# Attention of a macaron block on one core: the first quad prepared sequence by sequence, later units' splits moved into the first attention step

## The chip, the cores and the metric

One core of a Trainium2 chip. The metric is device time in microseconds of one execution, the median of the runs shown; less is better.

## What is computed

Eight sequences of 256 tokens of width 128 pass through an expert layer, an attention layer and again the expert layer, each in front of a layer norm and added to its input:

```
x = x + 0.5 * ffn(layernorm(x))
x = x + attn(layernorm(x))
x = x + 0.5 * ffn(layernorm(x))

attn: xn = x * rsqrt(mean(x*x) + 1e-6) * norm_w
      q, k, v = xn @ Wq.T + bq, xn @ Wk.T + bk, xn @ Wv.T + bv      (16 heads of 8)
      out = softmax(causal(q k^T / sqrt(8))) v
      return xn + out @ Wo.T + bo
ffn:  token goes to the one of 8 experts with the largest gate probability,
      relu(x W1 + b1) W2 + b2, times that probability
```

## The kernel before

The 2048 tokens are 16 tiles of 128. The program has five instruction streams written out by hand, one for each engine: TensorE (pe), VectorE (dve), ScalarE (act), GpSimd (pool) and SyncE (sp), which issues most DMAs. Each stream runs strictly in its written order; between streams there are semaphores, and wait_ge holds the whole stream of its engine.

The program has these stages: the first expert layer in tokens sorted by expert, which scatters its result to x_d in DRAM; the reload of x (four DMAs of four tiles each, x_ld); the preparation of attention; eight attention steps, one for each sequence; the second expert layer.

The preparation works in quads of four tiles, that is two sequences. For quad q: ln_stats (dve), ln_scale (pool), ln_bias and ln_apply (dve and act, two tiles each), quad_turn (pe, transposes to bank 0 or 1), quad_copy (act, to xnT), quad_qk (pe, q and k for 512 tokens, L1225), quad_v (pe, L1232), the v bias (dve, L944), and then q and k are each split into three bf16 parts: quad_split1 (act, L648), the rest (dve, quad_rest, L949), quad_split2 (act, L654), and quad_split3 (dve, L956 to L958), which also repeats two parts by copies. spl is a ring of three quads. split_stores (sp, L364 and L365) writes a sequence's six-fold stack to sp_d in DRAM by four DMAs of 192 KB, and stack_load (sp, L376) reads a half of the heads back into qz and ks by four DMAs of 96 KB. All four DMAs of both sequences of a quad signal q_std[q], and the loads wait for 128 of it. residual (pool, L492 to L496) adds the normalised input to x, three operations per quad.

An attention step b has two halves (of the heads) with six units each. In each unit TensorE computes scores_k of sequence b (L1280, L1286), from which act takes exp (L671), pool masks (L533) and TensorE multiplies by v (pv, L1303, L1306), and also scores_q of sequence b + 1 (mask matrix L1253 or L1261, products L1256 or L1265), of which dve takes row maxima (max_unit, L968, L972). The maxima of a half of the heads go through max_split (pool, five operations, L511 to L519), turn_max (pe, L1314), max_copy (act, L678) and max_rows (sp, L381), a DMA that puts them as three more rows under the stack; scores_k of that half waits for it. The scores_q of sequence 0 have no step to lie in: TensorE does them between the preparation and step 0.

So the order on SP in front of the steps is: stores of sequences 0 and 1, all loads of 0, stores of 2 and 3, all loads of 1, max_rows(0, 0, 0), stores of 4 and 5, and stores of 6 and 7 in the halves of step 0.

Of the kernel before, what the change touches and what calls it, by code (L numbers as in the profile page):

```python
# [27 lines left out]
ALU = mybir.AluOpType  # L28
# [3 lines left out]
P = 128  # L32
D = 128
# [21 lines left out]
CNT_BANK = (2, 3)  # L55
LATE_UNITS = [(0, 4), (4, 8), (8, 12), (12, 14), (14, 16)]
# [41 lines left out]
def build(nc, x_in, wqkvo, cols_in, rows_in, w_gate, experts_in, const_in, out):  # L98
    ctx = ExitStack()
    with ctx:  # L100
# [142 lines left out]
        e_xs = [sems(f"tile_loaded{f}_", RING) for f in range(2)]  # L243
# [18 lines left out]
        q_s1 = sem("quad_split1")  # L262
        q_r = sem("quad_split1_rest")
        q_s2 = sem("quad_split2")
        q_spl = sem("quad_split3")
        q_std = sems("quad_splits_stored", NQ)
# [34 lines left out]
        def units(n):  # L301
            return LATE_UNITS if n == 2 else [(4 * q, 4 * q + 4) for q in range(NQ)]

# [6 lines left out]
        def _(sp):  # L310
# [23 lines left out]
            def tile_loads(f):  # L334
# [5 lines left out]
                for t in range(NS):  # L340
                    if t >= RING:
                        sp.wait_ge(e_st[f][(t - RING) % OUT], 16 * ((t - RING) // OUT + 1))
                    sp.dma_start(xs_sb[:, t % RING, :], disp_d[f][bass.ds(rows_[t % 4], P), :]
                                 ).then_inc(e_xs[f][t % RING], 16)
# [7 lines left out]
            def split_stores(*seqs):  # L352


                for b in seqs:
                    q = b // 2
                    sp.wait_ge(q_spl, q + 1)
                    toks = slice(b % 2 * T, (b % 2 + 1) * T)
                    for t, first, last in ((0, spl[:, q % SPL, 0:1, 0, toks].broadcast_to((P, 3, T)),
# [4 lines left out]
                        sp.dma_start(dst[:, 0:3, :], first).then_inc(q_std[q], 16)  # L364
                        sp.dma_start(dst[:, 3:6, :], last).then_inc(q_std[q], 16)  # L365

            def stack_load(b, k, half):

                r0 = b * (2 * t_rows) if isinstance(b, int) else sp.snap(b * (2 * t_rows))
# [1097 lines left out]
```

## Time and profile before

| | |
|---|---|
| runs | 353.55, 354.95, 354.32 us; median 354.32 |
| the profiled execution | 352.22 us, of which the span is 350.5 |
| busy share of the span | PE 72%, DVE 64%, POOL 51%, ACT 40% |
| mean granted TensorE clock | 0.885 |

Busy shares are of the whole span. Times in the trace count from the start of the span. PE busy says how long matmuls were under way, not how well they used the array. The granted clock is 1.00 at 2.4 GHz and 0.50 at 1.2 GHz.

### The profile page before, as it was taken

Reading aid. Unit: us, or ns where it says so; the run is one execution under the profiler, and the core shown is the slowest. Engines: PE = TensorE matmul, PEld = TensorE weight load, DVE = VectorE, ACT = ScalarE, POOL = GpSimd, SP = SyncE. Lnnn points to the kernel's source line nnn. Section 1 sums busy time; section 2 is a strip of 40 time slices with the busy share of each in tenths; the row PEclk is TensorE's granted clock in tenths of the full one; section 3 lists DMA queues with packets and bytes.
Section 4 is the critical chain, followed back from the end, with each engine's and each line's share of the span. In section 5 each row is a group of like instructions: output and inputs, shape, how many; then the busy total and the mean of one; then the engine's idle time right before and its main releaser. Section 6 shows DMA issues by size and latency. Waiting matters only on the chain.

```text
span 350.5 us, 7325 instructions
## 1 busy us (share of the span) xinstructions
PE 253.5 (72%) x2094; PEld 184.7 (53%) x2094; DVE 225.2 (64%) x691; ACT 139.9 (40%) x330; POOL 177.3 (51%) x304
## 2 busy tenths in 40 slices
PE   0660099999318557699999999999776305999980
PEld 0650089999314333345555555554543305999970
DVE  5885048887365887467676677676764471888760
ACT  3410034444114640266666657677431101444420
POOL 7757405454546741246665565556447640354452
PEclk9999999999957995599999999999965555999996
DMA  7957232332040636744222122110001264033300
GB/s 207 411 200 226 95 104 72 106 90 83 6 120 0 180 106 207 228 141 137 62 68 61 46 62 69 57 48 4 2 32 64 87 182 122 25 100 106 104 20 1
DMA packets 34753, 35.40 MB, mean 101 GB/s; under 512 B 3964, under 2 KB 28673, under 8 KB 34720
## 3 DMA queue, kind: packets, MB, share of 16 engines
q1 hardware_dynamic: 29984, 27.07, 25.5%
q0 software_dynamic: 3008, 6.34, 5.5%
q10 hardware_dynamic: 1728, 1.59, 1.6%
q8 instruction: 16, 0.26, 0.3%
q14 instruction: 17, 0.14, 0.2%
HBM read 20.05 MB, written 15.65 MB: 102 GB/s over the span
## 4 chain that ended last, share of the span: by engine, by line
PE 52%; POOL 13%; DMA 9%; issue 8%; DVE 7%; SPq 7%; ACT 1%; POOLq 0%; DVEq 0%; ACTq 0%
PE bank L1167 12%; PE bank L1178 10%; POOL disp_d L455 6%; PE bank L1280 5%; PE bank L1306 4%; SPq L376 3%; PE bank L1256 3%; PE bank L1303 3%; DMA xs_sb<-disp_d 2%; POOL rs L447 2%; PE bank L1286 2%; DMA disp_d<-row,slot 2%; PE bank L1253 2%; PE bank L1322 2%; PE bank L1159 2%
## 5 line engine op out<-in xcount | busy, mean ns | idle before, releaser
L671 ACT ACTIVATE pT<-bank 128x512 f32<-128x512 f32 x96 | 57.3, 597 | 49.8 <-PE bank L1280 26.5
L968 DVE TENSOR_REDUCE mh<-bank 128x2 f32<-128x512 f32 x64 | 44.1, 689 | 16.4 <-PE bank L1256 15.9
L533 POOL TENSOR_SCALAR_AFFINE_SELECT pT<-pT 128x512 f32<-128x512 f32 x64 | 40.6, 635 | 27.3 <-ACT pT L671 26.8
L1167 PE MATMUL bank<-xsT,ew 128*128 128x128 f32 x368 | 51.6, 286 | 0.1
L1178 PE MATMUL bank<-experts,hT 128*128 x368 | 48.7, 276 | 0.0
L1167 PEld LDWEIGHTS bank<-xsT,ew 128*128 128x128 f32 x368 | 47.5, 202 | 0.6 <-issue 0.3
L862 DVE TENSOR_SCALAR hT<-bank,ew 128x128 f32<-128x128 f32 x92 | 28.0, 346 | 27.8 <-PE bank L1167 26.7
L1178 PEld LDWEIGHTS bank<-experts,hT 128*128 128x128 f32 x368 | 44.8, 192 | 0.3 <-issue 0.3
L609 ACT ACTIVATE hT<-bank,ew 128x128 f32<-128x128 f32 x92 | 28.7, 363 | 32.8 <-PE bank L1167 32.8
L455 POOL DMA_INDIRECT disp_d<-row,slot x32 | 31.6, 988 | 18.7 <-issue 8.3
L463 POOL DMA_INDIRECT out<-ys_sb,xs_sb x23 | 22.5, 980 | 33.3 <-DVE ys_sb L886 32.7
L463 POOL DMA_INDIRECT x_d<-ys_sb,xs_sb x23 | 22.7, 986 | 31.9 <-DVE ys_sb L886 29.4
L1159 PE MATMUL bank<-cst,xs_sb 128*128 128x128 f32 x46 | 13.8, 300 | 31.7 <-DMA xs_sb<-disp_d 31.7
L972 DVE TENSOR_REDUCE mh<-bank 128x4 f32<-128x512 f32 x32 | 22.2, 693 | 18.5 <-PE bank L1265 18.4
L603 ACT COPY xsT<-bank 128x128 f32<-128x128 f32 x46 | 12.2, 265 | 51.5 <-PE bank L1159 51.5
L1280 PE MATMUL bank<-qz,ks 99*128 99x512 bf16 x64 | 25.8, 403 | 2.8 <-DMA qz<-mT 2.8
L1256 PE MATMUL bank<-ks,qz 96*128 96x256 bf16 x128 | 27.2, 297 | 0.0
L1159 PEld LDWEIGHTS bank<-cst,xs_sb 128*128 128x128 f32 x46 | 6.9, 150 | 32.9 <-DMA xs_sb<-disp_d 32.7
L870 DVE TENSOR_SCALAR ew<-experts 128x644 f32 x46 | 22.7, 500 | 2.3 <-issue 1.7
L1253 PE MATMUL bank<-cb 128*128 128x256 bf16 x64 | 19.0, 296 | 3.8 <-DMA ks<-sp_d 2.5
L1306 PE MATMUL bank<-pT,va 128*32 128x256 f32 x256 | 21.5, 409 | 0.0
L878 DVE TENSOR_TENSOR yb<-bank,ew 128x128 f32<-128x128 f32 x46 | 13.4, 292 | 12.4 <-PE bank L1178 12.4
(126 smaller groups left out, 446.1 us busy)
## 6 DMA issues: line engine op xcount, KB each, us to landing
sp_d<-spl SPq DMA_DIRECT2D x32, 192.0 KB, 2.9
xs_sb<-disp_d SPq DMA_DIRECT2D x46, 129.0 KB, 2.2
experts<-in_experts SPq DMA_DIRECT2D x8, 578.0 KB, 8.8
qz<-sp_d SPq DMA_DIRECT2D x32, 96.0 KB
ks<-sp_d SPq DMA_DIRECT2D x32, 96.0 KB
disp_d<-pad ACTq DMA_DIRECT2D x12, 129.0 KB, 3.5
row<-in_x SPq DMA_DIRECT2D x4, 256.0 KB, 4.0
row<-x_d SPq DMA_DIRECT2D x4, 256.0 KB, 3.8
```

The costliest lines, as they stand in the source:

```text
L455: pool.indirect_dma_start(disp_d[f][:, :], bass.IndirectOffsetOnAxis(ap=slot[:, t:t + 1], axis=0), row[:, t, :], None).then_inc(d_tok[f], 16)
L463: pool.indirect_dma_start(target[:, :], bass.IndirectOffsetOnAxis(ap=xs_sb[:, t % RING, ID:ID + 1].bitcast(U32), axis=0), ys_sb[:, t % OUT ...
L533: pool.affine_select(out=p_, in_=p_, pattern=[[0, 4], [1, P]], compare_op=ALU.is_ge, fill=0.0, base=0, channel_multiplier=-1).then_inc(a_p ...
L609: mm = act.activation(hT[:, par, c, :], bank[2 + 2 * par][:, c * P:(c + 1) * P], ACT.Relu, bias=ew[:, k, HID + c:HID + c + 1])
L671: act.activation(pT[:, u, :], bank[2 + u % 2][:, :], ACT.Exp, scale=SCALE).then_inc(a_e, 1)
L862: i1 = dve.tensor_scalar(hT[:, par, c, :], bank[3 + 2 * par][:, (c - 2) * P:(c - 1) * P], ew[:, k, HID + c:HID + c + 1], 0.0, ALU.add, ALU ...
L968: dve.tensor_reduce(mh[:, half, 1, :, 2 * pp + w], bank[u % 2][:, :].rearrange("p (h n) -> p h n", h=2), AX.X, ALU.max).then_inc(a_mx, 1)
L1167: mm = pe.matmul(bank[2 + 2 * (k % 2) + c // 2][:, (c % 2) * P:(c % 2 + 1) * P], ew[:, k % WRING, c * P:(c + 1) * P], xsT[:, k % 2, :], st ...
L1178: mm = pe.matmul(bank[6 + k % 2][:, 0:D], hT[:, k % 2, c, :], w2.rearrange("p a c -> p (a c)"), start=(c == 0), stop=(c == HC - 1))
L1256: mm = pe.matmul(ov[:, j, :], qz[k][0:SROWS, half, j, pair - 4 * half, P:T], ks[k][0:SROWS, pair, :], start=False, stop=True, **MM_BANK)
L1280: mm = pe.matmul(ov, ks[k][0:KROWS, pair, 0:P], qz[k][0:KROWS, half, :, pair - 4 * half, :], start=True, stop=True, **MM_BANK)
L1306: mm = pe.matmul(o[32 * h:32 * h + 32, pp * T:(pp + 1) * T], va[:, k, 0, 8 * j + pair, :], pT[:, 3 * pp + h // 2, j * T:(j + 1) * T], star ...
```

## The change

Attention is now prepared in five units, the first two of one sequence each (MID_UNITS). All functions take the unit's width. What else changes:

- Stores signal by sequence (q_std[b], 64). On SP the four DMAs of a sequence are followed at once by loads that need them alone; max_rows(0, 0, 0) stands ahead of the second half's loads of sequence 1; stores of sequence 2 come behind it, those of 3 to 7 in steps 0, 0, 1, 2 and 3. The loop over steps is written out on SP.
- The two repeats of split parts move from dve to act (quad_repeat, semaphore q_cp).
- The v bias becomes an operation of its own (quad_vbias), done later.
- On pool, residual waits for unit 1's third split; residual 1 is behind max_split(0, 0), residual 2 between the halves of step 0, residual 3 behind step 0.
- Unit 3's rest stands behind the first six maxima on dve; unit 4's q/k product stands between turn_max and the last four score units on TensorE, its v product at the end of step 0's first half; their later splits are in step 0's code on act and dve.
- The semaphores of the expert stage's tile loads are shared by both layers.

The core of the diff (ln_out(q) is ln_bias and ln_apply of unit q):

```diff
+MID_UNITS = [(0, 2), (2, 4), (4, 8), (8, 12), (12, 16)]
+NU = len(MID_UNITS)
+V_BANK = (6, 7, 6, 7, 7)
+QK_BANK = (2, 4, 2, 4, 4)
...
-            return LATE_UNITS if n == 2 else [(4 * q, 4 * q + 4) for q in range(NQ)]
+            return ([(4 * q, 4 * q + 4) for q in range(NQ)], MID_UNITS, LATE_UNITS)[n]
...
-                    q = b // 2
+                    q, toks = unit_of(b)
+                    sp.wait_ge(q_cp, q + 1)
...
+                if half == 0:
+                    sp.wait_ge(q_std[b], 64)
...
             split_stores(0, 1)
-            sp.wait_ge(q_std[0], 128)
-            for half in range(2):
-                stack_load(0, 0, half)
-            split_stores(2, 3)
-            for half in range(2):
-                stack_load(1, 1, half)
-
-            def step(b, k, half, more, stores=()):
-
-                if half == 0:
-                    max_rows(b, k, 1)
-                elif more >= 1:
-                    max_rows(b + 1, 1 - k, 0)
-                split_stores(*stores)
-                if more >= 2:
-                    stack_load(b + 2, k, half)
+            stack_load(0, 0, 0)
+            stack_load(0, 0, 1)
+            stack_load(1, 1, 0)
             max_rows(0, 0, 0)
-            split_stores(4, 5)
-            sp.wait_ge(q_std[1], 128)
-            for half in range(2):
-                step(0, 0, half, 2, stores=(6 + half,))
-            for q in range(2, NQ):
-                sp.wait_ge(q_std[q], 128)
-            with sp.Fori(0, 2) as i:
+            stack_load(1, 1, 1)
+            split_stores(2)
+            stores = {(0, 0): (3,), (0, 1): (4,), (1, 1): (5,), (2, 1): (6,), (3, 1): (7,)}
+            for b in range(B):
                 for half in range(2):
-                    step(2 * i + 1, 1, half, 2)
-                for half in range(2):
-                    step(2 * i + 2, 0, half, 2)
-            for b, more in ((5, 2), (6, 1), (7, 0)):
-                for half in range(2):
-                    step(b, b % 2, half, more)
+                    if half == 0:
+                        max_rows(b, b % 2, 1)
+                    elif b + 1 < B:
+                        max_rows(b + 1, (b + 1) % 2, 0)
+                    split_stores(*stores.get((b, half), ()))
+                    if b + 2 < B:
+                        stack_load(b + 2, b % 2, half)
...
-            ln_scale(1, 0)
-            for q in range(1, NQ):
+            for q in range(NU):
                 ln_scale(1, q)
-                residual(q - 1)
-            residual(NQ - 1)
+            pool.wait_ge(q_spl, 2)
+            residual(0)
...
             max_split(0, 0)
-            for half in range(2):
-                step(0, half)
+            residual(1)
+            step(0, 0)
+            residual(2)
+            step(0, 1)
+            residual(3)
...
+            def quad_repeat(q):
+
+                w = width(q)
+                act.wait_ge(q_s1, q + 1)
+                act.copy(spl[:, q % SPL, 2, 1, 0:w], spl[:, q % SPL, 0, 1, 0:w])
+                act.wait_ge(q_s2, q + 1)
+                act.copy(spl[:, q % SPL, 2, 0, 0:w], spl[:, q % SPL, 1, 0, 0:w]).then_inc(q_cp, 1)
...
+            quad_copy(0)
+            ln_apply(1, 1)
+            quad_copy(1)
+            quad_split1(0)
+            quad_split1(1)
+            quad_split2(0)
+            quad_repeat(0)
+            ln_apply(1, 2)
+            quad_split2(1)
+            quad_repeat(1)
+            quad_copy(2)
+            ln_apply(1, 3)
+            quad_copy(3)
+            quad_split1(2)
+            ln_apply(1, 4)
+            quad_split2(2)
+            quad_repeat(2)
+            quad_copy(4)
+            quad_split1(3)
...
+            quad_split2(3)
+            quad_repeat(3)
+            quad_split1(4)
+            step(0, 0, True, first=True)
+            quad_split2(4)
+            quad_repeat(4)
+            step(0, 1, True, first=True)
...
+            ln_stats(1, 0)
+            ln_stats(1, 1)
+            ln_out(0)
+            ln_out(1)
+            ln_stats(1, 2)
+            quad_rest(0)
+            ln_stats(1, 3)
+            quad_split3(0)
+            quad_rest(1)
+            ln_out(2)
+            quad_split3(1)
+            ln_out(3)
+            ln_stats(1, 4)
+            quad_vbias(0)
+            quad_vbias(1)
+            quad_rest(2)
+            ln_out(4)
+            quad_split3(2)
+            quad_vbias(2)
...
+                    if first:
+                        if (half, u) in ((0, 1), (1, 0)):
+                            quad_vbias(3 + half)
+                        if (half, u) in ((0, 4), (1, 3)):
+                            quad_split3(3 + half)
...
-            dve.wait_ge(q_vc, NQ)
-            for u in range(2, 6):
+            for u in range(6):
                 max_unit(0, 0, u)
-            v_spread(0, 0)
+            quad_rest(3)
             for u in range(6):
                 max_unit(0, 1, u)
+            v_spread(0, 0)
+            quad_rest(4)
...
             quad_turn(0)
-            for q in range(NQ):
-                quad_qk(q)
-                quad_v(q)
-                if q + 1 < NQ:
-                    quad_turn(q + 1)
+            quad_turn(1)
+            quad_qk(0)
+            quad_qk(1)
+            quad_v(0)
+            quad_turn(2)
+            quad_v(1)
+            quad_qk(2)
+            quad_turn(3)
+            quad_v(2)
+            quad_qk(3)
+            quad_v(3)
+            quad_turn(4)
...
+                    if first and (half, u) == (0, 3):
+                        pe.wait_ge(q_r, NU)
+                    if first and (half, u) == (0, 5):
+                        quad_v(4)
...
+            pe.wait_ge(q_Tc, NU)
+            for u in range(6):
+                scores_q(0, 0, 0, 0, u)
+            pe.wait_ge(q_vc, 3)
+            scores_q(0, 0, 0, 1, 0)
+            scores_q(0, 0, 0, 1, 1)
+            turn_max(0, 0)
+            quad_qk(4)
+            for u in range(2, 6):
+                scores_q(0, 0, 0, 1, u)
```

GpSimd, from the last residual to sequence 0's first maxima split. The names are tiles: res is the residual's buffer, mb and mr the split maxima, pT the exponentials. Before:

```order
L492 TENSOR_TENSOR res<-row,rows 128x512
L494 TENSOR_TENSOR res<-res,rows 128x512
L496 TENSOR_TENSOR row<-row,res 128x4x128
L511 TENSOR_TENSOR mb<-mh,zero 128x2x8
L513 TENSOR_TENSOR mr<-mh,mb 128x16
L515 TENSOR_TENSOR mb<-mr,zero 128x2x8
L517 TENSOR_TENSOR mr<-mr,mb 128x16
L519 TENSOR_TENSOR mb<-mr,zero 128x2x8
```

Now, from the last mask of step 0's first half on:

```order
L532 AFFINE_SELECT pT<-pT 128x512
L492 TENSOR_TENSOR res<-row,rows 128x512
L494 TENSOR_TENSOR res<-res,rows 128x512
L496 TENSOR_TENSOR row<-row,res 128x4x128
L510 TENSOR_TENSOR mb<-mh,zero 128x2x8
L512 TENSOR_TENSOR mr<-mh,mb 128x16
L514 TENSOR_TENSOR mb<-mr,zero 128x2x8
L516 TENSOR_TENSOR mr<-mr,mb 128x16
```

Residual 2 (L492 to L496) now stands between a mask (L532) and the split of sequence 1's first maxima (L510 on), which followed each other before.

TensorE, around the transposition of sequence 0's first maxima (tile mb; xnT is the transposed input, cb the constants, ks and qz the stacks). Before:

```order
L1253 MATMUL bank<-cb 128x2x128
L1256 MATMUL bank<-ks,qz 128x256 x2
L1314 MATMUL bank<-cb,mb 24x128 x2
L1261 MATMUL bank<-cb 128x512
L1265 MATMUL bank<-ks,qz 128x128 x4
```

Now:

```order
L1305 MATMUL bank<-cb 128x2x128
L1308 MATMUL bank<-ks,qz 128x256 x2
L1366 MATMUL bank<-cb,mb 24x128 x2
L1270 MATMUL bank<-xnT,wt 128x512 x2
L1313 MATMUL bank<-cb 128x512
L1317 MATMUL bank<-ks,qz 128x128 x4
```

The product of unit 4 (L1270, two matmuls of 512 columns) now stands behind the transposition and ahead of four score units.

ScalarE, from the last q/k copies to the first step (mT is the copy of the transposed maxima). Before:

```order
L641 COPY xnT<-bank 128x512
L654 CAST spl<-qkr 128x1024
L648 ACTIVATE spl<-bank,cols 128x512 x2
L654 CAST spl<-qkr 128x1024
L678 COPY mT<-bank 24x256
L671 ACTIVATE pT<-bank 128x512 x3
L678 COPY mT<-bank 24x256
L671 ACTIVATE pT<-bank 128x512 x6
```

Now:

```order
L643 COPY xnT<-bank 128x512
L652 ACTIVATE spl<-bank,cols 128x512 x2
L702 COPY mT<-bank 24x256
L659 CAST spl<-qkr 128x1024
L665 COPY spl<-spl 128x512
L667 COPY spl<-spl 128x512
L652 ACTIVATE spl<-bank,cols 128x512 x2
L695 ACTIVATE pT<-bank 128x512 x3
L702 COPY mT<-bank 24x256
L695 ACTIVATE pT<-bank 128x512 x3
L659 CAST spl<-qkr 128x1024
L665 COPY spl<-spl 128x512
L667 COPY spl<-spl 128x512
```

Second splits (CAST), repeats and unit 4's first split (L652) now stand behind the copy of the maxima, and unit 4's second split and repeats between the exponentials of the two halves.

## Rows read from the trace of the kernel before

**Rows 1.** The page, chain that ended last, share of the span by engine.
```profile
PE 52%; POOL 13%; DMA 9%; issue 8%; DVE 7%; SPq 7%; ACT 1%; POOLq 0%; DVEq 0%; ACTq 0%
```

**Rows 2.** The same chain in order of time: start us, us, what.
```profile
96.13 2.93 DMA row<-x_d
...
104.86 3.78 PE bank L1225 x4
...
113.71 2.13 DVE spl L958
...
119.82 2.96 DMA sp_d<-spl
...
141.42 3.31 DMA qz<-mT
```

**Rows 3.** Timeline of the preparation: start us, us, engine, line, operation.
```profile
108.67 1.26 ACT L648 ACTIVATE spl<-bank,cols 128x512 bf16<-128x512 f32 x2 [3.87 <-PE bank L1225]
...
112.01 1.05 ACT L654 CAST spl<-qkr 128x1024 bf16<-128x1024 f32 x1
...
113.63 2.20 DVE L958 TENSOR_TENSOR spl<-qkr,spl 128x1024 bf16<-128x1024 f32 x1
...
118.22 1.98 PE L1225 MATMUL bank<-xnT,wt 128*128 128x512 f32 x4 [0.68 <-ACT xnT L641]
...
120.87 1.21 DVE L958 TENSOR_TENSOR spl<-qkr,spl 128x1024 bf16<-128x1024 f32 x1
```

**Rows 4.** Timeline, first and last operation of one residual on POOL.
```profile
123.20 1.19 POOL L492 TENSOR_TENSOR res<-row,rows 128x512 f32<-128x512 f32 x1 [2.40 <-ACT row L574]
...
125.80 1.23 POOL L496 TENSOR_TENSOR row<-row,res 128x512 f32<-128x512 f32 x1
```

**Rows 5.** Stretches: length, PE, PEld, DVE, ACT, POOL busy (count), granted clock, DMA share, GB/s.
```profile
105.00:107.00 2.00, 2.00 (x3) 0.97 (x4) 0.78 (x1) 0.00 (x0) 1.86 (x2) 0.50 0.00 0
109.00:111.00 2.00, 1.08 (x9) 0.92 (x8) 1.04 (x2) 1.70 (x4) 0.17 (x1) 0.91 0.00 0
128.00:131.00 3.00, 1.12 (x6) 0.73 (x6) 2.49 (x5) 0.74 (x1) 0.00 (x0) 0.80 0.48 150
134.00:137.00 3.00, 2.71 (x13) 1.32 (x14) 2.52 (x6) 0.00 (x0) 0.22 (x1) 0.50 0.80 235
150.00:152.00 2.00, 2.00 (x23) 0.84 (x22) 1.28 (x2) 0.60 (x1) 0.28 (x1) 0.92 0.51 145
```

**Rows 6.** Timeline around sequence 0's scores and maxima; last, the page's row of maxima.
```profile
125.40 0.72 SPq L376 DMA_DIRECT2D ks<-sp_d  x1
...
129.88 0.39 PE L1253 MATMUL bank<-cb 128*128 128x256 bf16 x1 [2.54 <-DMA ks<-sp_d]
...
130.07 0.63 PE L1256 MATMUL bank<-ks,qz 96*128 96x256 bf16 x2
...
138.72 0.36 ACT L678 COPY mT<-bank 24x256 bf16<-24x256 bf16 x1 [7.41 <-PE bank L1314]
...
L968 DVE TENSOR_REDUCE mh<-bank 128x2 f32<-128x512 f32 x64 | 44.1, 689 | 16.4 <-PE bank L1256 15.9
```

**Rows 7.** Timeline of step 0 and the start of step 1.
```profile
144.87 0.58 PE L1280 MATMUL bank<-qz,ks 99*128 99x512 bf16 x1 [2.76 <-DMA qz<-mT]
...
152.31 0.38 PE L1280 MATMUL bank<-qz,ks 99*128 99x512 bf16 x1
...
152.73 0.63 POOL L533 TENSOR_SCALAR_AFFINE_SELECT pT<-pT 128x512 f32<-128x512 f32 x1 [0.38 <-ACT pT L671]
...
153.33 0.22 POOL L511 TENSOR_TENSOR mb<-mh,zero 128x16 bf16<-128x16 f32 x1
...
155.30 0.28 PE L1314 MATMUL bank<-cb,mb 128*24 128x128 bf16 x2
...
158.42 0.38 PE L1280 MATMUL bank<-qz,ks 99*128 99x512 bf16 x1
...
161.43 0.28 PE L1314 MATMUL bank<-cb,mb 128*24 128x128 bf16 x2
```

More of the change, by code:

```diff
@@ L242, in build @@
         e_w = sems("expert_weights_copied", 2)
-        e_xs = [sems(f"tile_loaded{f}_", RING) for f in range(2)]
+        e_xs = sems("tile_loaded", RING)
         e_T = sems("sorted_transposed", 2)
@@ L262, in build @@
         q_s1 = sem("quad_split1")
+        q_cp = sem("quad_splits_repeated")
         q_r = sem("quad_split1_rest")
@@ L301, in units, with width, unit_of @@
         def units(n):
-            return LATE_UNITS if n == 2 else [(4 * q, 4 * q + 4) for q in range(NQ)]
+            return ([(4 * q, 4 * q + 4) for q in range(NQ)], MID_UNITS, LATE_UNITS)[n]
+        def width(q):
+            return (MID_UNITS[q][1] - MID_UNITS[q][0]) * P
+        def unit_of(b):
+            n = next(n for n, (t0, t1) in enumerate(MID_UNITS) if t0 <= 2 * b < t1)
+            return n, slice((2 * b - MID_UNITS[n][0]) * P, (2 * b + 2 - MID_UNITS[n][0]) * P)
         MM_BANK = dict(skip_group_check=True)
@@ L572, in ln_apply @@
                 t0, t1 = units(n)[q]
-                for t in tiles or range(t0 + (2 if n < 2 else q == 4), t1):
+                for t in tiles or range(t0 + ((t1 - t0) // 2 if n < 2 else q == 4), t1):
                     i1 = act.activation(xn[:, t, :], x[:, t, :], ACT.Identity, bias=nb[:, t:t + 1],
@@ L640, in quad_copy @@
                 need(act, q_v, q - 1)
-                act.copy(xnT[:, q % 2, :], bank[q % 2][:, :]).then_inc(q_Tc, 1)
+                act.copy(xnT[:, q % 2, 0:width(q)], bank[q % 2][:, 0:width(q)]).then_inc(q_Tc, 1)
             def quad_split1(q):
@@ L645, in quad_split1 @@
                 if q >= SPL:
-                    act.wait_ge(q_std[q - SPL], 128)
+                    t0, t1 = MID_UNITS[q - SPL]
+                    for b in range(t0 // 2, t1 // 2):
+                        act.wait_ge(q_std[b], 64)
                 for t in range(2):
-                    mm = act.activation(spl[:, q % SPL, 0, t, :], bank[2 + 2 * (q % 2) + t][:, :], ACT.Identity,
+                    mm = act.activation(spl[:, q % SPL, 0, t, 0:width(q)],
+                                        bank[QK_BANK[q] + t][:, 0:width(q)], ACT.Identity,
                                         bias=cols[:, t:t + 1])
@@ L709, in _ @@
             max_copy(0, 0)
-            for half in range(2):
-                step(0, half, True, first=True)
+            quad_split2(3)
[5 more added lines that the diff above has]
+            step(0, 1, True, first=True)
             with act.Fori(0, 2) as i:
@@ L1229, in quad_v @@
             def quad_v(q):
[L1230 to L1232 removed]
+                need(pe, q_vc, q if q == 4 else q - 1)
+                for t in range(MID_UNITS[q][1] - MID_UNITS[q][0]):
+                    mm = pe.matmul(bank[V_BANK[q]][:, t * D:(t + 1) * D], xnT[:, q % 2, t * P:(t + 1) * P],
                                    wt[:, 2, :], start=True, stop=True)
@@ L1392, in late_routing @@
                     ranks(1, 1)
-            for half in range(2):
-                for u in range(6):
-                    scores_q(0, 0, 0, half, u)
-                    if half == 1 and u == 1:
-                        pe.wait_ge(q_r, NQ)
-                        pe.wait_ge(q_vc, NQ)
-                        turn_max(0, 0)
+            pe.wait_ge(q_Tc, NU)
[8 more added lines that the diff above has]
+                scores_q(0, 0, 0, 1, u)
             pe.wait_ge(a_mtc, 1)
```

81 lines of the change are left out of this document (31 added, 50 removed).

## The prediction

> **What bounds the kernel now.** I read the page's shares and clock line first, then the chain of work that ended last in order of time, then the timeline from the end of the first expert stage to the third attention step, and last the busy time by stretches around the changes of clock.
>
> The shares of the chain put 52% on TensorE, which says little about the part that is changed [rows 1]. In order of time the chain shows it better. The tokens are reloaded at 96.13 and land at 99.06. The first attention step starts at 144.87 [rows 7]. Between the two lie 45.8 us in which the chain passes through every engine [rows 2]: the first quad's q/k product (3.78 us), its last split (2.13), eight stores, the landing of the last one (2.96), eight stack loads, eight more stores, eight more loads, and then the maxima rows (141.42, landed 3.31 later). That is the prologue. From there on the chain is TensorE's own instructions, back to back: the steps are bound by TensorE as long as nothing it waits for is late. So a change of the prologue pays only by what it moves the start of the steps, and pays back whatever it puts into the steps that TensorE must wait for.
>
> **First splits.** A unit now holds one sequence, two tiles in place of four. Before, the first splits were complete at 115.84 (113.71 + 2.13), 16.8 us after the landing. Now unit 0 needs about half the time at each station: statistics, scale, normalisation, transposes and copy take until about 102.7. TensorE's queue is in order, and unit 1's transposes stand ahead of unit 0's product, so that starts at about 103.9. At the half-rate clock the product takes 1.9 us (half of 3.78) [rows 2]: 105.8. The first ACT split is about 0.8 us for 256 columns (the 512-column pair is 1.26), but unit 1's first split, which waits for its product at 107.5, is next on ACT, so the second split of unit 0 (0.6, from 1.05 for the double width) starts at 108.4 and ends at 109.0; DVE's third split (0.65, from 1.21) ends at 109.7 [rows 3]. The two repeats that moved from DVE to ACT are no row of before on ACT; I bound each by 0.4 to 0.6 us and take 0.4 here, and 0.6 at full width. Unit 0 is complete at 109.8, **6 us earlier**. Unit 1, behind it on ACT and DVE, at 113.3. The residual work on POOL no longer runs there: it waits for unit 1's third split, so that split costs nearer the 1.21 row than the 2.20 row that shared its time with POOL [rows 3, 4].
>
> **Stores and loads on SP.** Four stores for sequence 0 end at 112, the last lands by 114.5 (its issue plus 2.96 [rows 2]); stores of sequence 1 occupy SP until 115.5. The first half's four loads follow at 0.76 each and end at 118.6. Before, the fourth load was issued at 125.40 and TensorE started 4.48 us later [rows 6]; the same distance from 117.85 gives 122.3, 7.6 us earlier.
>
> **Start of the scores.** Here another wait ends last. TensorE's first scores now also wait for the copy of unit 4's transposes, which stand on ACT behind units 2 and 3. Adding up units 2 to 4 on ACT and DVE (q/k product 1.98 at full clock, first split 1.26, second 1.05, two repeats 1.2) brings that copy to 124.2, or to 125.9 if the clock rises a unit later. So the scores start at **124.3 to 126.0, against 129.88**.
>
> **From scores to steps.** Six score units take 0.72 us each at full clock (DVE's maxima, 0.689 each, set the pace) or 1.03 at half clock (0.39 for the mask, 0.63 for the products, as the first unit's row begins) [rows 6]. Before, the maxima copy was ready at 139.08 [rows 6] but its row transfer stood behind eight loads until 141.42 [rows 2]. Now only four loads of sequence 1 are ahead of it, and SP is done with them at 124.8, so these 2.3 us go. But unit 4's q/k product (2.0 at full, 3.8 at half clock) now stands between the transposition of the maxima and the last four score units, in order on TensorE, and the step cannot begin before them. Sum at full clock: maxima complete 129.2, split on POOL 130.7, transposition 131.1, product 133.1, four units paced by DVE: **steps at 136.0**. With the scores at half clock and full clock reached during unit 4's product: 126.0 + 6.2 + 0.7 + 1.5 + 0.5, then 2.4, then 2.9 = **140.2**. With half clock right through: **142.8**. Before: 144.87.
>
> **The clock.** The granted clock was 0.50 through the first quad, 0.91 in 109 to 111, still 0.80 in 128 to 131 on average, 0.50 in 134 to 137 and up again only in 150 to 152, five microseconds into the steps [rows 5]. It rose after an unbroken stretch of f32 products, and fell after TensorE had been idle ahead of the scores; the scores, although dense, did not raise it. Now the first unbroken stretch is 5.0 us long (103.3 to 108.4), and there are some 3 us of near idleness before 124.3. Rows of this trace fit both outcomes. I take the middle of 136.0 and 140.2: **138.0**.
>
> The Trainium skill, TensorE: Matmul & The Clock Gate, "What's actually happening", says that the throttled state is the default and activity releases it. By that alone the unbroken scores would soon run at 2.4 GHz, and the steps start at 136.0. The trace speaks against it: in 134 to 137 TensorE was busy 2.71 of 3.00 us and stayed at 0.50 [rows 5].
>
> **Inside the first steps.** Three of four residuals move into POOL's step code. One is 3.83 us from its start to its end (123.20 to 127.03 [rows 4]). Residual 1 lies between the two maxima splits of sequence 0, 5 us apart, and costs nothing. Residual 2 stands after the last mask of the first half and ahead of sequence 1's maxima split. Before, that mask ended at 153.36 and the split started at 153.33, with its transposition on TensorE at 155.30, 2.99 after the half began at 152.31 [rows 7]. Unit 4's v product (1.05) now lengthens the first half, so the mask ends when the second half begins; 3.93 of residual and 1.5 of split and latency put the transposition at 5.5 instead of 2.99: **2.5 us stall**. Residual 3 does the same in the half that began at 158.42 (transposition at 161.43; its last mask taken to end 1.05 after the start, as 153.36 was after 152.31): 1.05 + 3.93 + 1.5 = 6.5 against 3.0: **3.5 us stall**. DVE's wait for all residuals ends in the same interval and adds nothing of its own. ACT's late split and repeats of unit 4 (2.25 us) and DVE's v biases and third splits (0.69 and 1.21 to 2.20 each) lie beside these stalls. The first half itself gets longer by DVE's work: it starts on sequence 1's maxima 2.3 us late (last split rest 1.4, spread 0.3) and carries 2.2 us more; I get 7.65 us, where TensorE alone would need some 7.2.
>
> **The sum.** Steps at S, first half 7.65, second half 6.11 + 2.54, stall 3.5: the place that was at 158.42 is now at S + 19.8. The gain is 138.6 - S. With S = 138.0 it is **0.6 us**. The steps behind are TensorE's and unchanged; the stores of sequences 5 to 7 sit on SP after each maxima row and before loads that wait longer anyhow. The profiled execution was 352.22 (span 350.5), 2.1 below the median of 354.32. It would be 351.6, the median **353.7**. A measurement of this kernel can tell about 0.5%, 1.8 us, from no change, so this is no change.
>
> **Rivals.** *Full clock through the scores:* S = 136.0, gain 2.6, 351.7; if DVE's work and one of the stalls hide partly, 350.5. For it: five unbroken microseconds of f32 products at the start, as those that ended in 109.2; a shorter idle stretch with a transposition in it. Against: the clock fell here before.
>
> *Slower:* the clock falls in the wait for unit 4's copy at 120.7 to 124.3 and stays at 1.2 GHz until the steps are running, as before. Then unit 4's product costs 3.8 us in the middle of the scores, S = 142.8, the POOL stalls are unchanged, and 4.2 us are lost: 358.5. It decides from S = 138.6 on; already S = 140.4 is slower by 0.5%. For it: the clock rows from 131 to 150. Against: unit 4's product is just the kind of work during which it rose at 109.
>
> *The change doesn't do what it says:* sequence 0's loads could still wait behind sequence 1's stores, and the maxima row behind loads. By the order on SP it costs 1.1 us and nothing; this is in the sum.
>
> **Chances.** Forecast (S from 136.8 to 140.4) 0.39; full clock and faster by over 0.5% 0.36; slower by over 0.5% 0.25. The forecast's own range is 351.9 to 356.1. The range for 8 in 10 reaches to the first rival's lower end and into the slower one: **350.2 to 357.3**.
>
> **What would show it.** Sequence 0's first store issued near 110 (115.90 before); first scores near 125; the maxima row issued at once after its copy; first step between 136 and 143; POOL's residuals of 3.8 us ahead of two maxima splits, each with a TensorE gap of 2.5 to 3.5 us in front of the transposition of the maxima. I am wrong if these gaps are absent or if the scores wait for the loads rather than for ACT's copy.

## The result and the profile after

The changed kernel takes 357.73 us (median of 20 runs, 355.04 to 359.91), the kernel before 353.39 (20 runs, 350.09 to 355.59): a ratio of 1.0115, 95% interval 1.0091 to 1.0139. It is **slower by 1.15%**, some 4.1 us, where 353.7 and no change were forecast. 357.73 lies 0.4 us above the range. Ratios leave out the few executions that are slower than the rest (one of 518.58 us in rows_only below), and the profiled execution of res_front below is such a one: 352.17 us, at a median of 350.45.

The profiled execution took 359.83 us (span 358.1), 7.6 more than that of before. Of these, the reload of the tokens is issued 1.99 later (98.12 against 96.13), before any of the changed attention code, and 2.2 come after the projection named below. Shifts of this size are between all the traces: the reload is issued at 96.13 to 97.33 in the four whose attention is prepared as before and at 96.53 to 98.87 in the eight prepared in units, and from that projection to the end it is 178.6 to 183.5. Whether this is scatter alone, or the change adds something at either end, no run settles. So I measure from the issue of the reload. Up to the output projection of sequence 0 in step 1, the first place where the changed part is over, it is 75.05 us before (96.13 to 171.18) and 78.48 after (98.12 to 176.60): **3.4 us more**, which is about what the medians say. The projection (L1335, now L1387) in the two timelines, before and after:

```profile
171.18 0.71 PE L1335 MATMUL bank<-wt,anT 128*128 128x128 f32 x4
```

```profile
176.60 0.71 PE L1387 MATMUL bank<-wt,anT 128*128 128x128 f32 x4
```

The chain that ended last, of after, in order of time:

```profile
98.12 2.84 DMA row<-x_d
...
115.10 3.59 PE bank L1270 x4
...
125.32 0.49 ACT xnT L643
...
133.68 3.71 PE bank L1270 x4
...
151.05 1.17 POOL row L496
...
162.51 1.19 POOL row L496
```

SyncE's share of the whole chain fell from 7% [rows 1] to 1%; its loads and stores are no longer in this stretch. In their place stand ScalarE's late copies, unit 4's product (133.68, 3.71 at half clock) and, in the steps, GpSimd's residuals (L496). The timeline of after, the places that answer to [rows 3, 6, 7]:

```profile
111.37 0.36 SPq L377 DMA_DIRECT2D sp_d<-spl  x1
...
124.31 1.23 DVE L988 TENSOR_TENSOR spl<-qkr,spl 128x1024 bf16<-128x1024 f32 x1 [1.36 <-ACT spl L659]
...
125.85 0.39 PE L1305 MATMUL bank<-cb 128*128 128x256 bf16 x1 [1.78 <-ACT xnT L643]
...
133.72 0.36 ACT L702 COPY mT<-bank 24x256 bf16<-24x256 bf16 x1 [6.77 <-PE bank L1366]
...
134.11 0.80 SPq L396 DMA_DIRECT2D qz<-mT  x1
...
140.13 0.38 PE L1332 MATMUL bank<-qz,ks 99*128 99x512 bf16 x1
...
147.81 0.38 PE L1332 MATMUL bank<-qz,ks 99*128 99x512 bf16 x1
...
148.44 1.18 POOL L492 TENSOR_TENSOR res<-row,rows 128x512 f32<-128x512 f32 x1
...
152.18 0.22 POOL L510 TENSOR_TENSOR mb<-mh,zero 128x16 bf16<-128x16 f32 x1
...
153.73 0.37 PE L1366 MATMUL bank<-cb,mb 128*24 128x128 bf16 x2 [2.87 <-POOL mb L518]
...
159.24 0.51 PE L1332 MATMUL bank<-qz,ks 99*128 99x512 bf16 x1
...
159.90 1.19 POOL L492 TENSOR_TENSOR res<-row,rows 128x512 f32<-128x512 f32 x1
...
164.04 1.29 DVE L998 TENSOR_REDUCE mh<-bank 128x2 f32<-128x512 f32 x2 [3.86 <-POOL row L496]
...
164.80 0.39 PE L1313 MATMUL bank<-cb 128*128 128x512 bf16 x1 [2.80 <-DVE mh L998]
...
165.34 0.28 PE L1366 MATMUL bank<-cb,mb 128*24 128x128 bf16 x2
```

Columns are start, duration, engine, line, operation, and in brackets the idle time before it and what ended it. The first store is issued at 111.37, 13.25 after the reload (before: 19.77). The maxima row goes out 0.03 us after its copy ends (134.08, 134.11), where it had waited 2.3. The steps start at 140.13, 42.01 after the reload against 48.74. The third split (L988) runs in 1.23 us without GpSimd beside it. So the front is **6.7 us shorter**. Then residual 2 starts at 148.44, sequence 1's maxima split only at 152.18, and TensorE has waited 2.87 us for it when it transposes at 153.73. The same again behind 159.24: VectorE's first maxima of sequence 2 wait for residual 3 until 164.04, TensorE's third score unit waits 2.80 us for them (164.80), and the transposition comes at 165.34.

The granted clock of after, by stretches (the third number from the end; ahead of it length and busy times of PE, PEld, DVE, ACT and POOL, behind it the DMA share and GB/s):

```profile
113.00:118.00 5.00, 4.84 (x12) 3.07 (x13) 3.08 (x14) 2.54 (x7) 1.75 (x3) 0.50 0.92 272
...
126.00:138.00 12.00, 10.95 (x39) 4.76 (x38) 6.66 (x11) 3.87 (x7) 4.67 (x8) 0.50 0.12 39
140.00:150.00 10.00, 8.61 (x85) 4.65 (x83) 9.74 (x17) 6.69 (x12) 5.56 (x11) 1.00 0.52 154
150.00:154.00 4.00, 1.13 (x13) 0.65 (x9) 1.17 (x2) 0.76 (x2) 3.61 (x8) 0.84 0.24 77
154.00:159.00 5.00, 5.00 (x30) 1.88 (x30) 2.52 (x3) 2.40 (x5) 1.39 (x3) 0.50 0.53 155
160.00:165.00 5.00, 2.20 (x24) 0.85 (x24) 1.14 (x3) 1.69 (x3) 4.53 (x8) 1.00 0.26 79
166.00:169.00 3.00, 3.00 (x24) 0.88 (x22) 1.84 (x4) 1.73 (x4) 0.98 (x3) 0.56 0.01 4
```

This is the part the forecast left out. TensorE was busy 1.13 of the 4 us from 150 to 154, and in all of 154 to 159 the clock was 0.50; again 2.20 of 5 us from 160 to 165, and then 0.56 in 166 to 169. In the kernel before it was 0.92 in 150 to 152 [rows 5], and full behind that:

```profile
152.00:158.00 6.00, 6.00 (x66) 2.94 (x64) 3.95 (x7) 4.38 (x8) 3.44 (x10) 1.00 0.53 164
```

### The profile page after: what moved, and what is told of

The parts are those of the page before. It is cut to its first block, busy times and chain, and to the rows that moved or that the text cites. A ratio compares the mean times of both kernels' runs of the same rounds, so it can differ in the third digit from the quotient of the medians.

```text
span 358.1 us, 7277 instructions
## 1 busy us (share of the span) xinstructions
PE 259.1 (72%) x2098; PEld 189.0 (53%) x2098; DVE 219.2 (61%) x688; ACT 143.9 (40%) x344; POOL 177.2 (49%) x306
## 4 chain that ended last, share of the span: by engine, by line
PE 50%; POOL 14%; issue 12%; DVE 10%; DMA 8%; ACT 3%; ACTq 1%; SPq 1%; POOLq 1%; DVEq 0%
PE bank L1211 11%; PE bank L1222 9%; PE bank L1358 4%; PE bank L1332 4%; PE bank L1308 3%; POOL pT L532 3%; PE bank L1270 3%; POOL disp_d L455 2%; PE bank L1355 2%; POOL rs L447 2%; PE bank L1313 2%; DMA x_d<-ys_sb,xs_sb 2%; PE bank L1374 2%; DMA xs_sb<-disp_d 2%; PE bank L1317 2%
## 5 line engine op out<-in xcount | busy, mean ns | idle before, releaser
L532 POOL TENSOR_SCALAR_AFFINE_SELECT pT<-pT 128x512 f32<-128x512 f32 x64 | 41.1, 645 | 25.1 <-ACT pT L695 24.9
L1211 PE MATMUL bank<-xsT,ew 128*128 128x128 f32 x368 | 52.5, 289 | 0.0
L1222 PE MATMUL bank<-experts,hT 128*128 x368 | 50.1, 281 | 0.0
L1222 PEld LDWEIGHTS bank<-experts,hT 128*128 128x128 f32 x368 | 46.3, 197 | 0.3 <-issue 0.3
```

The source lines that it names most:

```text
L532: pool.affine_select(out=p_, in_=p_, pattern=[[0, 4], [1, P]], compare_op=ALU.is_ge, fill=0.0, base=0, channel_multiplier=-1).then_inc(a_p ...
L1211: mm = pe.matmul(bank[2 + 2 * (k % 2) + c // 2][:, (c % 2) * P:(c % 2 + 1) * P], ew[:, k % WRING, c * P:(c + 1) * P], xsT[:, k % 2, :], st ...
L1222: mm = pe.matmul(bank[6 + k % 2][:, 0:D], hT[:, k % 2, c, :], w2.rearrange("p a c -> p (a c)"), start=(c == 0), stop=(c == HC - 1))
```

## The experiments

All ratios are against the kernel before, run on the same chip. Distances are in us and from the profiled execution of each: A from the reload's issue to the first step, B and C the halves of step 0, D from step 1's start to the projection in it. The before and after columns of this table come from the rows above and [rows 2, 7].

| kernel | ratio, 95% interval | A | B | C | D | sum |
|---|---|---|---|---|---|---|
| before | 1 | 48.74 | 7.44 | 6.11 | 12.76 | 75.05 |
| changed | 1.0115 (1.0091 to 1.0139) | 42.01 | 7.68 | 11.43 | 17.36 | 78.48 |
| res_front | 0.9859 (0.9795 to 0.9924) | 43.08 | 7.68 | 6.11 | 12.86 | 69.73 |
| res3_stays | 1.0032 (0.9991 to 1.0074) | 41.13 | 7.68 | 6.10 | 18.63 | 73.54 |
| fill | 1.0015 (0.9977 to 1.0054) | 40.75 | 7.68 | 11.59 | 13.56 | 73.58 |
| res_in_steps | 1.0238 (1.0193 to 1.0283) | 48.42 | 7.35 | 11.71 | 17.47 | 84.95 |
| rows_only | 1.0039 (1.0005 to 1.0074) | 47.33 | 8.96 | 10.01 | 12.74 | 79.04 |
| rows_spread | 0.9946 (0.9921 to 0.9971) | 47.51 | 6.72 | 7.48 | 12.75 | 74.46 |
| res_best | 0.9818 (0.9775 to 0.9861) | 41.97 | 7.68 | 6.11 | 12.87 | 68.63 |
| row_back | 0.9830 (0.9794 to 0.9867) | 42.24 | 7.68 | 6.89 | 12.74 | 69.55 |
| fill_front | 0.9816 (0.9784 to 0.9848) | 39.33 | 7.68 | 6.11 | 12.85 | 65.97 |
| best_fill | 0.9741 (0.9697 to 0.9785) | 40.94 | 7.72 | 6.10 | 12.86 | 67.62 |

A differs between executions of the same program. The changed kernel and fill have the same instructions up to the first step, and A is 42.01 and 40.75; the q/k product of unit 2 took 3.77 us in the one and 2.67 in the other, so the clock rose at another moment. A difference of a microsecond or so in A between two traces therefore shows nothing by itself.

### Residuals ahead of the steps

```diff
             pool.wait_ge(q_spl, 2)
             residual(0)
+            residual(1)
+            residual(2)
...
             max_split(0, 0)
-            residual(1)
+            residual(3)
             step(0, 0)
-            residual(2)
             step(0, 1)
-            residual(3)
```

> The changed kernel with residuals 1 and 2 of GpSimd ahead of sequence 0's first maxima split and residual 3 right behind it; none is left in the steps. Theory A (the loss is the two residuals in front of maxima splits, a wait of about 3 us each, and the half-rate clock that each wait brings): steps still start near 138 after a reload shifted as before, the two gaps of TensorE before the transposition of the maxima (2.87 and 2.80 us) are gone, the second half of step 0 takes 6.1 to 6.5 us in place of 11.4, and the time falls by 8 to 10 us against the changed kernel, to about 349, which is 1% faster than the kernel before. Theory B (unit 4's products and the late splits on ScalarE and VectorE in step 0 hold the step back): the second half stays above 9 us and the time at 355 to 358. Theory C (SyncE's stores in the steps delay the maxima rows): the same as B, with waits on the DMA of the maxima rows.

Measured 0.9859: 1.4% faster than the kernel before, 2.5% (9 us) faster than the changed kernel by the two ratios. C falls from 11.43 to 6.11 and D from 17.36 to 12.86, while B stays at 7.68. That settles it for theory A: unit 4's v product, the late splits and SyncE's stores are all still in the steps, and C and D are those of the kernel before. The three later runs with this order, and the maxima row where the change puts it (res_best, fill_front, best_fill) have C at 6.10 or 6.11 and D at 12.85 to 12.87 too. A is 1.1 longer; the section on GpSimd and VectorE below comes back to it.

### One residual left behind step 0

As above, but residual 3 stays behind step(0, 1).

> The changed kernel with residuals 1 and 2 ahead of the first maxima split, and residual 3 where the change has it, behind step 0. Theory A: the stall of the second half of step 0 goes (2.8 of wait and 2.5 of half-rate clock), the one of step 1 stays (3.1 and 1.5): 5 us less than the changed kernel, about 352.5, the same as the kernel before. Theories B and C: no difference from the changed kernel, 357 to 358.

Measured 1.0032, 0.8% (3 us) less than the changed kernel where 5 were expected; the traced stretch is 4.9 shorter. C is back at 6.10, as expected. D keeps its stall and is 18.63 instead of 17.36. TensorE waited 3.16 us in it (2.80 in the changed kernel), and what is left of the excess over 12.76 is 2.7 us (1.8): the clock penalty of the one stall left was larger here. The two stalls do not simply add.

### TensorE kept at work during the stalls

```diff
+            def fill(n):
+                for _ in range(n):
+                    pe.matmul(bank[7][:, :], wt[:, 0, :], xnT[:, 0, :], start=True, stop=True)
...
                             pe.wait_ge(a_mtc, 2 * b + 2)
+                            if first:
+                                pe.wait_ge(q_vc, NU)
+                                fill(3)
                             turn_max(b + 1, 0)
...
             pe.wait_ge(q_vc, NU)
+            fill(3)
             with pe.Fori(0, 2) as i:
```

> The changed kernel with three extra f32 matmuls of 512 columns into a free bank in front of the transposition of sequence 1's first maxima, and three more in front of the loop over steps, so that TensorE works where it waited for GpSimd. They add nothing to the result; the residuals stay in the steps. If the clock is part of the loss: the granted clock stays at 1.00 in both stretches, the second half of step 0 takes about 9 us in place of 11.4, and the time falls by 3 to 4 us to about 354. If only the wait counts: unchanged at 357.7, or slower by what the matmuls exceed the gaps (up to 1 us).

Measured 1.0015: 1.0% (3.5 us) less than the changed kernel, with six matmuls **more**. The residuals and their waits are as they were. The clock by stretches, and the first three extra matmuls (in two pieces each) in the place of the wait:

```profile
150.00:154.00 4.00, 3.85 (x21) 1.32 (x21) 0.98 (x3) 1.39 (x3) 3.10 (x8) 1.00 0.10 33
154.00:160.00 6.00, 6.00 (x45) 2.80 (x47) 2.30 (x3) 2.11 (x5) 4.78 (x5) 1.00 0.59 175
160.00:170.00 10.00, 9.35 (x95) 5.08 (x95) 7.35 (x14) 5.74 (x12) 6.73 (x23) 1.00 0.17 50
...
149.34 2.79 PE L1393 MATMUL bank<-xnT,wt 128*128 128x512 f32 x6
...
150.83 0.22 POOL L510 TENSOR_TENSOR mb<-mh,zero 128x16 bf16<-128x16 f32 x1
...
152.29 0.28 PE L1366 MATMUL bank<-cb,mb 128*24 128x128 bf16 x2
```

The clock stays at 1.00 behind both places. TensorE reaches the second three at 155.41 (one row of six pieces, 2.79), behind the last score unit of C and ahead of step 1 (158.04), so both sets stand in C, and C and D are read together: 25.15 against the changed kernel's 28.79 and 18.87 before. TensorE still transposes only at 152.29, since GpSimd's split began at 150.83, so the wait as such is there; what is gone is the half-rate clock after it. In step 1 the second three stand for most of the wait, of which 0.65 us is left. The wait and the clock are thus two costs, and this run prices the second, for both places, at 28.79 - 25.15 = 3.6 us by the traces and 3.5 by the times. (The 1.26 us by which A is shorter in this trace are not in the 3.6.)

### The kernel before, residuals put into its steps

Residuals 2 and 3 of the kernel before stand between the halves of step 0 and behind it; all else is the kernel before.

> The kernel before with one part of the change alone: residuals 2 and 3 of GpSimd stand between the halves of step 0 and behind step 0, as in the change; the preparation keeps its quads, its stores and its order. Theory A: TensorE waits for the maxima split at both places and the clock falls behind each wait, 8 to 10 us slower than the kernel before (about 2.5%), less up to 1 us that VectorE's splits gain when GpSimd does not share their time. If the stalls need the other parts of the change (late splits, units' products in step 0): under 3 us slower.

Measured 1.0238, 8.4 us slower than the kernel before. GpSimd's residual and split, TensorE's wait for them, and its next wait, in step 1:

```profile
154.12 1.18 POOL L492 TENSOR_TENSOR res<-row,rows 128x512 f32<-128x512 f32 x1
...
157.86 0.22 POOL L511 TENSOR_TENSOR mb<-mh,zero 128x16 bf16<-128x16 f32 x1
...
159.41 0.37 PE L1316 MATMUL bank<-cb,mb 128*24 128x128 bf16 x2 [3.26 <-POOL mb L519]
...
170.47 0.39 PE L1263 MATMUL bank<-cb 128*128 128x512 bf16 x1 [3.05 <-DVE mh L970]
```

C is 11.71 and D 17.47, as in the changed kernel (11.43, 17.36). This one part makes the whole loss by itself. The rest of the change is then worth 1.0238 - 1.0115, about 1.2%, some 4 us, if the two parts add; res_front, which has the rest of the change without the stalls, gained 1.4%.

### The maxima row ahead, alone and with spread stores

In the kernel before, only this on SyncE:

```diff
             split_stores(2, 3)
-            for half in range(2):
-                stack_load(1, 1, half)
+            stack_load(1, 1, 0)
+            max_rows(0, 0, 0)
+            stack_load(1, 1, 1)
...
-            max_rows(0, 0, 0)
             split_stores(4, 5)
```

> The kernel before with one part of the change alone: the DMA of sequence 0's first maxima rows stands behind the first half's loads of sequence 1 and ahead of the second half's and of the stores of sequences 4 and 5. If the row's place on SyncE was worth what the trace says (ready at 139.08, issued at 141.42), steps start 2.3 us earlier and the time falls by 2 to 3 us, to about 351. If TensorE's own scores, which end at 142.1, are next, it is 1 to 2 us less.

A miss: measured 1.0039, slower. The row goes out as its copy ends (141.51), and the step starts 1.4 earlier by A. But the next row, for the second half, is now ready while SyncE still issues the stores of sequences 4 and 5:

```profile
141.13 0.36 ACT L678 COPY mT<-bank 24x256 bf16<-24x256 bf16 x1 [6.77 <-PE bank L1314]
...
141.51 0.80 SPq L381 DMA_DIRECT2D qz<-mT  x1
...
142.37 0.79 SPq L376 DMA_DIRECT2D qz<-sp_d  x1
...
147.12 0.36 ACT L678 COPY mT<-bank 24x256 bf16<-24x256 bf16 x1 [0.32 <-PE bank L1314]
...
149.99 0.62 SPq L365 DMA_DIRECT2D sp_d<-spl  x1
...
150.72 0.78 SPq L381 DMA_DIRECT2D qz<-mT  x1
...
153.27 0.61 PE L1280 MATMUL bank<-qz,ks 99*128 99x512 bf16 x1 [3.18 <-DMA qz<-mT]
```

Copied by 147.48, issued at 150.72, and TensorE waited 3.18 us for it at 153.27, in front of a half that then took 10.01 us at a mean clock of 0.56. The eight stores stood between these two rows before, too. What has come between them are the four loads of sequence 1's second half: they were done before the first row, and now wait in the queue behind it until it is ready (142.37 on). Relieving one row had put the wait on the next. The second run also spreads the stores, one sequence to a half and behind that half's row. It differs in one more thing: SyncE waits for the stores of sequences 2 and 3 ahead of sequence 1's loads, which then start at 138.23 instead of the 135.62 of the run with the row alone; the first four still end before the row is ready.

> The kernel before with the maxima row ahead of the second half's loads of sequence 1, as in the run with that alone, and the stores of sequences 4 to 7 spread one sequence to a half of the steps, each behind the maxima row of that half. If that run lost because the second row then stood behind eight stores: its wait of 3.2 us for that DMA and the half-rate clock behind it go, steps start 2.3 us earlier than in the kernel before, 1 to 3 us faster than it. If something else held it back: the same as the kernel before or slower.

Measured 0.9946, 0.5% faster, about 1.9 us: the expected direction and size. Its trace has A only 1.2 shorter; the maxima copy itself came later than in the trace of before (its row is issued 44.40 after the reload, where the copy of before ended 42.95 after it), as it did in the run with the row alone (issued 44.53 after it). Why, I can't tell from these runs. C is 7.48 because step 1 begins with a wait of 1.21 us for its own row, though that was issued as soon as it was copied (154.88).

### GpSimd and VectorE in each other's way

In res_front VectorE's two normalisations of unit 4 took 2.60 us beside residual 1. One line in front of residual 1:

```diff
             residual(0)
+            pool.wait_ge(ln_xn[1], NU)
             residual(1)
```

> The variant with residuals ahead of the steps, with residual 1 waiting for the last unit's normalisation too. In that variant VectorE's normalisation of unit 4 took 2.60 us for two operations while residual 1 ran, against 0.60 in the changed kernel, and the scores began 0.8 us later. If that was the two engines in each other's way: the normalisation takes 0.6 again and the time falls by 0.5 to 1.5 us against that variant.

The timelines at that place, first res_front, then this one, and last res3_stays, which has residual 1 at the same place as res_front:

```profile
121.48 1.19 POOL L492 TENSOR_TENSOR res<-row,rows 128x512 f32<-128x512 f32 x1 [0.17 <-POOL row L496]
...
122.75 2.60 DVE L793 TENSOR_SCALAR row<-row,mv,rs 128x128 f32<-128x128 f32 x2
...
126.74 0.39 PE L1305 MATMUL bank<-cb 128*128 128x256 bf16 x1 [0.68 <-ACT xnT L643]
```

```profile
122.47 0.60 DVE L794 TENSOR_SCALAR row<-row,mv,rs 128x128 f32<-128x128 f32 x2
...
123.14 1.18 POOL L492 TENSOR_TENSOR res<-row,rows 128x512 f32<-128x512 f32 x1 [1.42 <-DVE row L794]
...
125.97 0.28 PE L1306 MATMUL bank<-cb 128*128 128x256 bf16 x1 [1.78 <-ACT xnT L644]
```

```profile
122.53 1.47 DVE L793 TENSOR_SCALAR row<-row,mv,rs 128x128 f32<-128x128 f32 x2
```

0.60 instead of 2.60, and the scores start 27.63 after the reload instead of 28.80. That the normalisation is slower beside residual 1 is shown: it took 2.60, 1.47 and 1.49 us in the three traces in which they run at the same time (res_front, res3_stays, fill_front), and 0.59 or 0.60 in the five others of the new preparation. That the extra line makes the kernel faster is not: measured 0.9818 against 0.9859, the intervals overlap, and while A is 41.97 against 43.08, it is 41.13 in res3_stays without the line. The version is 1.8% faster than the kernel before.

The same with the first maxima row put back behind the loads:

> The variant with residual 1 behind unit 4's normalisation, with sequence 0's first maxima row put back behind the second half's loads of sequence 1. SyncE would be done with these loads at about 129, before the row is ready at 134.3: no difference, 0.98 of the kernel before. If the place of the row on SyncE still matters in the new order: up to 3 us slower.

Measured 0.9830, no difference. With the loads pulled forward, the row's place among them no longer matters; C is 6.89 in this trace because step 1 began with a wait of 0.61 us for the DMA of its own row; whether that comes from the order or from scatter stays open, as the time shows no difference.

### The clock in the preparation

On res_front, extra matmuls where TensorE waited in the preparation (three behind unit 0's v product, two behind unit 4's transposes):

```diff
+            def warm(n, b):
+                for _ in range(n):
+                    pe.matmul(bank[b][:, :], wt[:, 0, :], wt[:, :, :].rearrange("p a c -> p (a c)"),
+                              start=True, stop=True)
...
             quad_v(0)
+            warm(3, 7)
...
             quad_turn(4)
+            warm(2, 1)
```

> The variant with residuals ahead of the steps, with extra f32 matmuls of 512 columns that nothing reads: three behind unit 0's v product and two behind unit 4's transposes, where TensorE waited. Theory on the clock: unit 2's q/k product takes about 2.0 us in place of 3.8, the scores and unit 4's product run at 2.4 GHz, steps start 2 to 4 us earlier, and the time falls by as much against that variant (349 of its chip's 355, to about 347). If the maxima on VectorE and the late copies on ScalarE set the pace anyway: under 1 us.

```profile
109.00:113.00 4.00, 3.37 (x12) 1.56 (x10) 3.94 (x16) 2.46 (x7) 1.56 (x2) 1.00 0.10 27
113.00:118.00 5.00, 4.05 (x23) 2.89 (x24) 3.08 (x14) 3.27 (x9) 1.45 (x3) 1.00 0.94 275
...
126.00:132.00 6.00, 3.54 (x26) 1.71 (x25) 5.87 (x10) 0.05 (x1) 5.36 (x10) 1.00 0.17 56
132.00:136.00 4.00, 4.00 (x11) 1.76 (x12) 0.57 (x2) 3.36 (x6) 3.24 (x3) 0.59 0.13 31
...
115.02 1.98 PE L1270 MATMUL bank<-xnT,wt 128*128 128x512 f32 x4 [0.48 <-ACT xnT L643]
```

Measured 0.9816, and A is 39.33. That is 3.75 less than in the trace of res_front, which has the longest A of the six traces of the new preparation without extra matmuls (40.75 to 43.08). Unit 2's product takes 1.98 us, where those six have 2.59 to 3.78, and the scores run at 1.00 (126 to 132), where they ran at 0.50 in the changed kernel. Unit 4's product still fell into a stretch at 0.59. Both corrections together:

> Both corrections together: residuals ahead of the steps with residual 1 behind unit 4's normalisation, and the five extra f32 matmuls in the preparation. If the two gains are separate (about 0.8 us for the order, 3 to 4 us for the clock): 0.976 to 0.982 of the kernel before, the fastest of all versions. If the extra matmuls already stood in the gap that the order closes: the same as either alone, 0.982.

Measured **0.9741** (0.9697 to 0.9785): 2.6% faster than the kernel before and the fastest version here; either alone gave 0.9818 and 0.9816. The two gains would add from 0.9859 to 0.9775, which its interval holds; but each of them alone lies within the noise of res_front, so that they add is not shown. The gain of the extra matmuls is best seen against row_back (0.9830, 0.9794 to 0.9867), run on the same chip and different only in them and in the place of one row: 0.9%, about 3 us. Unit 2's product takes 1.98 us in this trace too, but A is 40.94, only 1.0 less than in res_best: the clock was 0.94 in 128 to 132 and 0.50 in 132 to 136, so unit 4's product took 3.78.

## Why the prediction was wrong

Nearly every station of the forecast was met in its time, and the sum failed in one term.

- **Start of the steps.** The middle of two bounds, 138.0, was taken for S. Measured from the reload (A 42.01, added to 96.13) it is 138.14. That it is so near is partly luck: the same program gave 136.9 in the trace of fill. First splits at 111.29, less the 1.99 of shift, are 109.3 (forecast 109.7), the first store 109.4, the first scores 123.9 (124.3 to 126.0). That the copy for unit 4 and not the loads ends the wait ahead of the scores was right: the trace names L643. Of the clock, the first unbroken stretch raised it, the wait behind it lowered it, and unit 2's product took 3.77. It was then low in the scores, as in the case summed to 140.2, but it did not rise in unit 4's product: that took 3.71 us, where 2.4 was summed. This stood against scores that began 2.1 us sooner than in that case, and so S fell between the two bounds with neither of their stories true.
- **First half of step 0.** 7.65 forecast, 7.68 measured.
- **The two stalls.** As waits, 2.5 and 3.5 us were forecast; TensorE waited 2.87 for the split and 2.80 for VectorE's maxima, which in turn waited for the last residual (forecast to cost nothing of its own; GpSimd's split ended at 165.06, 0.3 us behind that wait). The transpositions came 5.92 and 6.10 us into their halves, 5.5 and 6.5 forecast.
- **The failed step** is "Inside the first steps": a stall was priced as its wait alone. The clock was treated as an affair of the preparation, and step 0's second half and step 1 were summed at the 6.11 and 12.76 us they take at 2.4 GHz. C was 11.43 where 8.65 was forecast, D 17.36 where 12.76 + 3.5 = 16.3 was. Together 3.9 us. The run with TensorE kept busy takes away 3.5 us, and nothing else was changed in it. The forecast had read from its own rows that the clock fell after an idle stretch ahead of the scores; it did not apply this to the two stalls that it forecast.
- **The base.** 353.7 + 3.9 = 357.6 looks like the 357.73 measured, but that is luck too. The forecast started from a median of three runs, 354.32; with the 353.39 of twenty it would be 352.8, and 352.8 + 3.9 = 356.7, some 1.0 us short.
- **The rivals.** The time came out near the slower rival's 358.5, and of its clock the larger part came true: 0.50 through the scores and unit 4's product, up again only a microsecond ahead of the steps (the masks of the score units take 0.42 at 138.04 and 0.28 at 139.03). But its loss was to come from there, by S = 142.8, and S was 138.1: the loss came from the waits in the steps and the low clock behind them. The faster rival (S = 136.0) did not happen here, and the run with extra matmuls in the preparation shows that it would have needed the clock: A is 39.33 there, S = 135.5 (137.1 in the second trace with them).
- **The rule of the Trainium skill** (TensorE: Matmul & The Clock Gate, "What's actually happening") was read only for its one half, that activity releases the throttle. Its other half, that idleness is the throttled default, holds for both waits that this change makes, and the trace agrees: 0.50 in 154 to 159 behind 2.87 us of wait, 0.56 in 166 to 169 behind 2.80. Against the first half the scores again speak: TensorE was busy 10.95 of 12.00 us from 126 to 138 at 0.50.
- The range was too narrow by 0.4 us at its upper end: it had no room for the clock's cost behind the stalls. The forecast's own lower bound is also a slip: S = 136.8 gives a gain of 1.8 and 352.5, not 351.9.

What stays open: how the loss divides exactly between waits and clock (the clock's part depends on where the wait falls, as the 18.63 of the run with one residual left shows), and 0.7 us of the 4.1 that the two profiled stretches don't show, for which the shifts ahead of the reload and behind step 1 leave room.

## What to carry to other kernels

Work taken off a busy prologue and put between the steps of a TensorE-bound loop can cost twice when it stands ahead of something that TensorE waits for, as here: the wait, and the half-rate clock behind it. Before moving an operation on an in-order engine, find the instruction behind it that another engine waits for and put the operation after that one (as residual 1 was, at no cost), or into an idle stretch; here the same residuals, three lines higher, turned 1.2% slower into 1.4% faster. When a transfer is moved forward in a queue, look at once at the next transfer of the same kind, which then stands behind everything that the first was moved past, and all of that waits until the first is ready.

## What the runs showed of the hardware

Extra matmuls whose results nobody reads made the kernel faster: six in the steps took off 1.0%, with the granted clock at 1.00 where it had been 0.50, and five in the preparation 0.9% (best_fill against row_back), with unit 2's product at 1.98 us in both traces that have them.

In these traces the clock fell to 0.50 behind each of six waits in the steps of 2.80 to 3.26 us (changed kernel 2.87 and 2.80, res3_stays 3.16, res_in_steps 3.26 and 3.05, rows_only 3.18). Behind the 1.21 us of rows_spread and the 0.61 of row_back it did not: D is 12.75 and 12.74 there.

And VectorE's normalisation of two tiles took 1.47 to 2.60 us while a GpSimd tensor operation ran, 0.59 or 0.60 without one, in the same place of programs that differ in little else.
